# The last head's contraction, its row sums and the output tiles of an attention and feed-forward kernel

## The chip, the cores and the metric

The kernel runs on the 8 cores of one Trainium2 chip. Each core works on 256 of the 2048 tokens and holds all keys; nothing passes between cores. The metric is the device time of the slowest core in microseconds (us), the median of several runs. Engines: TensorE (PE in the profile; PEld are its weight loads), VectorE (DVE), ScalarE (ACT), GpSimd (POOL) and SyncE (SP), which issues most transfers. A "q" behind an engine's name (SPq) is its sequencer, which issues transfers and waits.

## The reference

One layer: attention with 8 heads over a low-rank latent, a residual sum and layer norm, a gated feed-forward block, and again a residual sum and layer norm.

```python
q = concat(c_q @ W_UQ + b_UQ, c_q @ W_QR + b_QR)      # 8 heads, 128 + 32 wide
k = concat(c_kv @ W_UK + b_UK, h @ W_KR + b_KR)
attn = softmax(q @ k.T / sqrt(160))
o = attn @ v                                          # v = c_kv @ W_UV + b_UV
x = layernorm(x + concat_heads(o) @ W_O + b_O)
h = silu(x @ w_gate.T * s) * (x @ w_up.T * s)
x = layernorm(x + h @ w_down.T * s)
```

All in float32, x is 2048 x 128, the latent 32 wide, the hidden layer 384.

## The kernel before, in words

A core's 256 queries are two tiles of 128 tokens (`TT`), its 2048 keys 16 tiles of 128 (`KT`). A head goes through four steps (`STEPS`), each with four key tiles; the 32 steps are numbered g = 0 to 31 (`NG`), so the last head has steps 28 to 31. In a step TensorE forms the scores, transposed (keys on the partitions, 256 queries along the free dimension), with two products per key tile (L750, L751) into one of two PSUM tiles. ScalarE takes the exponential of the whole step at once, 128 x 1024, into one of eight buffers `p_f` (L438). The softmax's row maximum is subtracted inside the product; VectorE has found it a head earlier (L472), from score pieces that TensorE computes for that alone (L714).

For the row sums the exponentials of a step are added up before TensorE sees them: a half sum `p_half` (128 x 512, the four key tiles become two; L341 on GpSimd), then a fold `p_fold` (128 x 256; L350). GpSimd does this for steps 0 to 29. The last two steps are VectorE's (`last_halves` L600, `last_folds` L607), in the order half 30, fold 30, half 31, fold 31; behind them VectorE adds head 6's output (`add_context`, L519) and takes head 7's reciprocals (L503).

The contraction uses the array as four quarters of 32 columns that work side by side, each writing 32 partitions of PSUM. Values are 32 wide, so a product of 16 key tiles with the exponentials (`keys_times_values`, L759) goes round the quarters: key tile kt to quarter kt mod 3, key tile 15 to quarter 3. A float32 product is two passes in the trace. The four quarters hold partial sums of one context vector; they are never added, since the projection that follows has its weights `wvo` (value weights times output weights) repeated in each quarter's 32 rows. `sum_of` (L766) multiplies a fold with a block of ones (128 x 32) in quarter 3, `SUM` = 96 being its first partition, and so gives the row sums. For heads 0 to 6 they stand in columns 256 to 511 of the context's PSUM bank, one ScalarE copy (L418) fetches both, and SP moves the sums by two small transfers to a column per query (L272), whose reciprocal VectorE takes (L506).

The last head has no time for that. Its sums go to another bank (`bank(5)`); `last_context` copies the context when all value products are done (L423), and then the sums when the last `sum_of` is done (L425). `project_context` (L822) multiplies the context with `wvo`, two tiles, and behind it (L829) a row of sums with a single one, which turns it into a column beside the 128 columns of the product. Order on TensorE at the end: projection of head 6, `last_contract`, projection of head 7, eleven warm-up products without use (`warm`), then the transposes of the normed rows and the feed-forward block.

The queues are in order. TensorE, VectorE, ScalarE, GpSimd and SP each run a list written by hand, with waits on semaphores (`pe.wait_ge(fold_ok, n)`). At the end SP waits for the second norm's first and second tile (`norm_ok`) and issues one output transfer for each (L282), then waits until both have landed.

Of the kernel before, what the change touches and what calls it, by code (L numbers as in the profile page):

```python
# [16 lines left out]
def attention_ffn(nc, x, xT, latw, qw, wqr, vw, ffw, out):  # L17
# [7 lines left out]
    P = 128  # L25
    T, D = x.shape
# [52 lines left out]
    with ctx:  # L79
# [9 lines left out]
        def views(t, *shapes):  # L89
# [47 lines left out]
        wvo = sb("wvo", [P, HEADS, D])  # L137
# [49 lines left out]
        half_ok, fold_ok, last_half, last_fold, ones_ok, sum_out = (  # L187
            sem(n) for n in ("half_ok", "fold_ok", "last_half", "last_fold", "ones_ok", "sum_out"))
        bias_ps, bias_ok, bias_sum = sem("bias_ps"), sem("bias_ok"), sem("bias_sum")
        den_in = [sem(f"den_in{n}") for n in range(2)]  # L190
# [40 lines left out]

        def sums_ps(hd):

            return (bank(5)[:, 0:T] if hd == HEADS - 1 else ctx_ps[:, T:2 * T])[SUM:P, :]
# [7 lines left out]
        def _(sp):  # L242
# [36 lines left out]
            for t in range(TT):  # L279

                sp.wait_ge(norm_ok, TT + t + 1)
                sp.dma_start(out_v[:, t, :], resid[:, t, :]).then_inc(out_ok, 16)  # L282
# [80 lines left out]
        def _(act):  # L363
# [56 lines left out]
            def last_context():  # L420

                act.wait_ge(pv_ok, HEADS)
                nc.scalar.copy(ctx_sb[:, HEADS - 1, 0:T], ctx_ps[:, 0:T]).then_inc(ctx_ok, 1)  # L423
                act.wait_ge(ones_ok, HEADS)
                nc.scalar.copy(ctx_sb[SUM:P, HEADS - 1, T:2 * T], sums_ps(HEADS - 1)).then_inc(sum_out, 1)  # L425
# [35 lines left out]
            for k in range(HT):  # L461
                act.wait_ge(gate_ok, k + 1)
                nc.scalar.activation(sil[:, k, :], bank(2 * k)[:, 0:T], ACT.Silu, scale=WSCALE).then_inc(sil_ok, 1)

        @block.vector
        def _(dve):
# [75 lines left out]
            nc.vector.memset(per_row[:, :], 1.0 / R).then_inc(filled, 1)  # L542
            nc.vector.memset(k_lo1[FEAT:FEAT + 1, :].bitcast(F32), -0.5).then_inc(filled, 1)
# [13 lines left out]
            for g, (hd, s) in enumerate(STEP):  # L557
# [81 lines left out]
        def _(pe):  # L639
# [122 lines left out]
            def sum_of(g):  # L762


                s = STEP[g][1]
                return nc.tensor.matmul(sums_ps(STEP[g][0]), ones[:, :], p_fold[g % NF][:, :],  # L766
                                        start=(s == 0), stop=(s == STEPS - 1), skip_group_check=True)
# [23 lines left out]
            def last_contract():  # L791

                pe.wait_ge(ctx_ok, HEADS - 1)
                pe.wait_ge(piece_max, PIECES)
                hd, g = HEADS - 1, NG - STEPS
                pe.wait_ge(pf_ok, g + 2)
                for kt in range(6):
                    keys_times_values(hd, kt)
                    if kt == 4:

                        pe.wait_ge(fold_ok, g + 1)
                        sum_of(g)
                pe.wait_ge(pf_ok, g + 3)
                for kt in range(6, 12):
                    keys_times_values(hd, kt)
                    if kt == 8:

                        pe.wait_ge(fold_ok, g + 2)
                        sum_of(g + 1)
                pe.wait_ge(pf_ok, g + 4)  # L810
                for kt in range(12, KT):
                    last = keys_times_values(hd, kt)
                last.then_inc(pv_ok, 1)
                for n in range(2):
                    pe.wait_ge(last_fold, n + 1)
                    last = sum_of(g + 2 + n)
                last.then_inc(ones_ok, 1)

            def project_context(hd):
                pe.wait_ge(ctx_ok, hd + 1)  # L820
                for t in range(TT):
                    last = nc.tensor.matmul(outp(hd, t)[:, 0:D], ctx_sb[:, hd, t * P:(t + 1) * P], wvo[:, hd, :],  # L822
                                            start=True, stop=True)
                    if hd < HEADS - 1:
                        last.then_inc(outp_ok, 1)
                if hd == HEADS - 1:
                    pe.wait_ge(sum_out, 1)
                    for t in range(TT):
                        nc.tensor.matmul(outp(hd, t)[:, D:OC], ctx_sb[SUM:SUM + 1, hd, T + t * P:T + (t + 1) * P],  # L829
                                         ones[SUM:SUM + 1, 0:1], start=True, stop=True).then_inc(outp_ok, 1)  # L830
# [48 lines left out]
            pe.wait_ge(filled, 3)  # L879
# [133 lines left out]
```

## Time and profile before

| | us |
|---|---|
| median of 3 runs | 108.99 (108.98 to 109.0) |
| the profiled execution | 109.46 |
| its span, slowest core (core 5) | 107.7 |
| span of the other cores | 106.1 to 107.4 |
| TensorE busy | 99.1 (92%) |
| GpSimd busy | 73.9 (69%) |
| VectorE busy | 66.2 (62%) |
| ScalarE busy | 55.2 (51%) |

The span runs from the first to the last instruction of the core; about 1.8 us of the execution's time lie around it. Busy time is a sum over a whole engine. The last 16 us of the span are what the change touches: until about 91 the loop over the heads, then the last head's contraction, its projection, the first norm, the feed-forward block, the second norm and the output transfers.

### The profile page before, as it was taken

How to read it: one execution, taken by the hardware profiler on the slowest of the kernel's cores; microseconds unless marked ns; L12 is line 12 of the kernel's file. 1: busy time of each engine (PE TensorE's matmuls, PEld its weight loads, DVE VectorE, ACT ScalarE, POOL GpSimd, SP SyncE). 2: the span in 40 equal slices, each digit the busy share in tenths (PEclk: the TensorE clock that was granted, in tenths of full speed). 3: DMA queues.
4: the chain of work that ended last, by engine and by line, in shares of the span. 5: the costliest groups of instructions: out<-in, count | busy, mean ns of one | idle time of the engine just before them, and what ended most of it. 6: DMA issues, size and time to landing. Idle time of an engine off the chain costs nothing.

```text
span 107.7 us, 2320 instructions; the slowest of 8 cores (106.1 to 107.7 us)
## 1 busy us (share of the span) xinstructions
PE 99.1 (92%) x867; PEld 70.8 (66%) x867; DVE 66.2 (62%) x157; ACT 55.2 (51%) x81; POOL 73.9 (69%) x86
## 2 busy tenths in 40 slices
PE   6969999999999999999999999999999999997920
PEld 2334546865897797688688868958877859562910
DVE  5201969396978489479668947958870021955551
ACT  3225763672476387566357628535644847911400
POOL 2026359908999979969978997996999899302020
PEclk9999999999999999999999999999999999999999
DMA  2999710010000000000000000001000000000001
GB/s 46 196 275 307 270 32 6 0 31 0 0 0 6 0 0 9 0 1 0 3 4 6 0 0 0 6 0 1 0 6 0 0 0 0 6 0 0 0 3 49
DMA packets 5983, 3.41 MB, mean 32 GB/s; under 512 B 4273, under 2 KB 5011, under 8 KB 5972
## 3 DMA queue, kind: packets, MB, share of 16 engines
q1 hardware_dynamic: 5784, 2.96, 11.6%
q10 hardware_dynamic: 188, 0.30, 0.9%
q8 instruction: 7, 0.11, 0.4%
q14 instruction: 4, 0.03, 0.1%
HBM read 2.88 MB, written 0.13 MB: 28 GB/s over the span
## 4 chain that ended last, share of the span: by engine, by line
PE 78%; issue 7%; DMA 6%; DVE 4%; ACT 1%; POOLq 1%; POOL 1%; SPq 0%; DVEq 0%
PE mscore L714 18%; PE ctx_ps L759 17%; PE score L750 14%; PE score L751 14%; DMA xT_sb<-in_xT 6%; PE score L650 3%; PE misc L822 3%; DVE mx_part L472 2%; PE ctx_ps L672 2%; PE misc L657 2%; PE score L664 1%; ACT p_f L438 1%; PE mscore L766 1%; POOLq L79 1%; POOL rstd L360 1%
## 5 line engine op out<-in xcount | busy, mean ns | idle before, releaser
L472 DVE TENSOR_REDUCE mx_part<-mscore 128x1 f32<-128x512 f32 x64 | 41.2, 686 | 14.3 <-PE mscore L714 13.8
L341 POOL TENSOR_TENSOR p_half<-p_f 128x512 f32<-128x512 f32 x30 | 39.1, 1304 | 4.1 <-ACT p_f L438 4.1
L438 ACT ACTIVATE p_f<-score 128x1024 f32<-128x1024 f32 x32 | 32.7, 1027 | 18.0 <-PE score L751 17.6
L750 PE MATMUL score<-q_hl,k_hi 128*128 128x256 f32 x128 | 32.5, 286 | 0.3 <-ACT p_f L438 0.3
L751 PE MATMUL score<-q_hm,k_lo 65*128 65x256 f32 x128 | 32.1, 284 | 0.0
L714 PE MATMUL mscore<-k_hi,q_hh 128*128 128x512 f32 x64 | 25.5, 447 | 0.6
L750 PEld LDWEIGHTS score<-q_hl,k_hi 128*128 128x128 f32 x128 | 24.4, 191 | 1.8 <-issue 1.2
L751 PEld LDWEIGHTS score<-q_hm,k_lo 65*128 65x128 f32 x128 | 24.4, 191 | 0.8
L350 POOL TENSOR_TENSOR p_fold<-p_half 128x256 f32<-128x256 f32 x30 | 22.3, 745 | 2.3
L759 PE MATMUL ctx_ps<-p_f,vals 128*32 128x256 f32 x256 | 18.9, 382 | 0.0
L714 PEld LDWEIGHTS mscore<-k_hi,q_hh 128*128 128x128 f32 x64 | 11.4, 188 | 9.7 <-issue 8.9
L759 PEld LDWEIGHTS ctx_ps<-p_f,vals 128*32 128x32 f32 x256 | 9.3, 109 | 6.1
L766 PE MATMUL ctx_ps<-p_fold,ones 128*32 128x256 f32 x56 | 13.2, 379 | 0.0
L418 ACT COPY ctx_sb<-ctx_ps 128x512 f32<-128x512 f32 x7 | 4.1, 587 | 10.8 <-PE ctx_ps L766 10.8
L360 POOL TENSOR_TENSOR rstd<-veps,mhalf 128x2 f32<-128x2 f32 x2 | 1.4, 700 | 10.8 <-DVE veps L534 10.8
L642 PE MATMUL mscore<-busy_w 128*128 128x512 bf16 x22 | 7.3, 498 | 1.1 <-DVE per_row L542 1.1
L491 DVE TENSOR_TENSOR q_hl<-misc,q_hh 64x256 fp32r<-64x256 f32 x8 | 3.4, 427 | 7.3 <-ACT q_hh L378 7.1
L298 POOL TENSOR_TENSOR k_lo<-k_f,k_hi 64x512 fp32r<-64x512 f32 x4 | 5.0, 1266 | 3.0 <-ACT k_f L373 3.0
L766 PEld LDWEIGHTS ctx_ps<-p_fold,ones 128*32 128x32 f32 x56 | 6.2, 110 | 0.0
L519 DVE SCALAR_TENSOR_TENSOR resid<-misc,rden,resid 128x128 f32<-128x128 f32 x14 | 4.3, 347 | 2.3 <-PE misc L822 1.5
L642 PEld LDWEIGHTS mscore<-busy_w 128*128 128x128 bf16 x22 | 2.5, 120 | 4.6 <-issue 2.5
L314 POOL COPY wq<-wqr_sb 33x256 f32<-33x256 f32 x2 | 0.7, 391 | 5.5 <-DMA wqr_sb<-in_wqr 5.5
(108 smaller groups left out, 93.1 us busy)
## 6 DMA issues: line engine op xcount, KB each, us to landing
xT_sb<-in_xT SPq DMA_DIRECT2D x4, 256.0 KB, 6.8
vw_sb<-in_vw SPq DMA_DIRECT2D x1, 708.0 KB, 8.8
wint<-in_ffw SPq DMA_DIRECT2D x1, 576.0 KB, 9.9
qw_sb<-in_qw ACTq DMA_DIRECT2D x1, 264.0 KB, 3.6
q_hm<-shift SPq DMA_DIRECT2D x14, 0.5 KB, 2.0
den<-ctx_sb SPq DMA_DIRECT2D x14, 0.5 KB, 2.0
resid<-in_x SPq DMA_DIRECT2D x1, 128.0 KB, 8.9
out<-resid SPq DMA_DIRECT2D x2, 64.0 KB, 1.6
```

Of the source, the lines that this page charges most:

```text
L298: nc.gpsimd.tensor_tensor(k_lo1[0:FEAT, chunk(c)], k_f[:, chunk(c)], k_hi2[0:FEAT, chunk(c)], ALU.subtract).then_inc(klo_ok, 1)
L341: nc.gpsimd.tensor_tensor(p_half[g % 4][:, :], p_f[g % NP][:, 0:2 * T], p_f[g % NP][:, 2 * T:4 * T], ALU.add).then_inc(half_ok, 1)
L350: nc.gpsimd.tensor_tensor(p_fold[g % NF][:, :], p_half[g % 4][:, 0:T], p_half[g % 4][:, T:2 * T], ALU.add).then_inc(fold_ok, 1)
L438: nc.scalar.activation(p_f[g % NP][:, :], score[g % 2][:, :], ACT.Exp, scale=SCALE).then_inc(pf_ok, 1)
L472: nc.vector.reduce_max(mx_part[:, hd * TT + t, c:c + 1], bank(4 + n % 2), AX.X).then_inc(piece_max, 1)
L519: nc.vector.scalar_tensor_tensor(out=resid[:, t, :], in0=outp(hd, t)[:, 0:D], scalar=rden[:, n:n + 1], in1=resid[:, t, :], op0=ALU.mult, o ...
L642: nc.tensor.matmul(dst, busy_w[:, :], busy_w[:, 0:1].to_broadcast([P, CH]), start=True, stop=True)
L714: nc.tensor.matmul(bank(4 + n % 2), q_hh[:, tile * P:(tile + 1) * P], k_hi2[:, chunk(c)], start=True, stop=True).then_inc(piece_ok, 1)
L750: nc.tensor.matmul(o, k_hi2[:, kt], q_hl[:, head_cols(hd)], start=True, stop=False)
L751: last = nc.tensor.matmul(o, k_lo1[:, kt], q_hm[:, head_cols(hd)], start=False, stop=True)
L759: return nc.tensor.matmul(ctx_ps[q * R:(q + 1) * R, 0:T], vals[:, kt, :], p_f[g % NP][:, a * T:(a + 1) * T], start=(kt < VG - 1 or kt == K ...
L766: return nc.tensor.matmul(sums_ps(STEP[g][0]), ones[:, :], p_fold[g % NF][:, :], start=(s == 0), stop=(s == STEPS - 1), skip_group_check=True)
```

## The change

- The stationary operand of the last head's sums is one column of ones instead of 32, and its result one partition, number 96, of the same PSUM columns as the context. So the context stands on partitions 0 to 95 in three quarters (key tile 15 goes to quarter 0) and the sums on partition 96.
- Step 30 is no longer folded: TensorE multiplies both halves of its half sum with the column of ones. VectorE's order becomes half 30, half 31, fold 31. The fold of step 31 is the last thing that TensorE takes, behind the value product of key tile 15.
- ScalarE makes one copy of partitions 0 to 96, when everything is there.
- `wvo` gets one more column. On partition 96 the last head's weights are set to zero and the new column to one, elsewhere the new column is zero; so one product over 97 partitions gives 128 columns of output and the sums in the 129th. Three memsets on VectorE do this: the column at the start, partition 96 at step 8 (`2 * STEPS`).
- The projection of head 6 moves behind `last_contract`. The wait for the last maximum ahead of the contraction goes, as `bank(5)` is no longer written there.
- The second output tile is issued by ScalarE's queue.

```diff
-        wvo = sb("wvo", [P, HEADS, D])
+        wvo_sb = sb("wvo", [P, HEADS * D + 1])
+        wvo = wvo_sb[:, 0:HEADS * D].rearrange("p (h d) -> p h d", h=HEADS)
...
-            for t in range(TT):
-
-                sp.wait_ge(norm_ok, TT + t + 1)
-                sp.dma_start(out_v[:, t, :], resid[:, t, :]).then_inc(out_ok, 16)
+
+            sp.wait_ge(norm_ok, TT + 1)
+            sp.dma_start(out_v[:, 0, :], resid[:, 0, :]).then_inc(out_ok, 16)
...
                 act.wait_ge(pv_ok, HEADS)
-                nc.scalar.copy(ctx_sb[:, HEADS - 1, 0:T], ctx_ps[:, 0:T]).then_inc(ctx_ok, 1)
                 act.wait_ge(ones_ok, HEADS)
-                nc.scalar.copy(ctx_sb[SUM:P, HEADS - 1, T:2 * T], sums_ps(HEADS - 1)).then_inc(sum_out, 1)
+                nc.scalar.copy(ctx_sb[0:SUM + 1, HEADS - 1, 0:T], ctx_ps[0:SUM + 1, 0:T]).then_inc(ctx_ok, 1)
...
+            act.wait_ge(norm_ok, 2 * TT)
+            act.dma_start(out_v[:, 1, :], resid[:, 1, :]).then_inc(out_ok, 16)
...
+            nc.vector.memset(wvo_sb[:, HEADS * D:], 0.0).then_inc(filled, 1)
...
+                if g == 2 * STEPS:
+
+                    dve.wait_ge(wvo_ok, 2)
+                    dve.wait_ge(filled, 4)
+                    nc.vector.memset(wvo_sb[SUM:SUM + 1, (HEADS - 1) * D:HEADS * D], 0.0).then_inc(last_ok, 1)
+                    nc.vector.memset(wvo_sb[SUM:SUM + 1, HEADS * D:], 1.0).then_inc(last_ok, 1)
...
-                dve.wait_ge(last_half, g - NG + 3)
+                dve.wait_ge(last_half, 2)
...
             last_halves(NG - 2)
-            last_folds(NG - 2)
             last_halves(NG - 1)
             last_folds(NG - 1)
...
+                def sum_row(part, start, stop):
+                    return nc.tensor.matmul(ctx_ps[SUM:SUM + 1, 0:T], ones[:, 0:1], part,
+                                            start=start, stop=stop, skip_group_check=True)
+
+                pe.wait_ge(ctx_ok, hd)
                 pe.wait_ge(pf_ok, g + 2)
+                pe.wait_ge(fold_ok, g + 1)
+                values_of(0, 3)
+                sum_row(p_fold[g % NF][:, :], True, False)
+                values_of(3, 3)
                 pe.wait_ge(pf_ok, g + 3)
+                values_of(6, 3)
+                pe.wait_ge(last_half, 1)
+                sum_row(p_half[(g + 2) % 4][:, 0:T], False, False)
+                values_of(9, 3)
+                sum_row(p_half[(g + 2) % 4][:, T:2 * T], False, False)
                 pe.wait_ge(pf_ok, g + 4)
+                values_of(12, 3)
+                pe.wait_ge(fold_ok, g + 2)
+                sum_row(p_fold[(g + 1) % NF][:, :], False, False)
+                values_of(15, 1).then_inc(pv_ok, 1)
+                pe.wait_ge(last_fold, 1)
+                sum_row(p_fold[(g + 3) % NF][:, :], False, True).then_inc(ones_ok, 1)
...
+                        pe.wait_ge(last_ok, 2)
+                        nc.tensor.matmul(outp(hd, t), ctx_sb[0:SUM + 1, hd, t * P:(t + 1) * P],
+                                         wvo_sb[0:SUM + 1, hd * D:(hd + 1) * D + 1],
+                                         start=True, stop=True).then_inc(outp_ok, 1)
...
+            last_contract()
+
             pe.wait_ge(added, (HEADS - 2) * TT)
             project_context(HEADS - 2)
-            last_contract()
             project_context(HEADS - 1)
```

## Rows read from the trace of the kernel before

**Rows 1.** The page's second part: TensorE's granted clock in 40 slices.

```profile
PEclk9999999999999999999999999999999999999999
```

**Rows 2.** Chain that ended last, the last head's end: start us, us, what.

```profile
93.80 0.77 PE mscore L766 x4
...
95.78 0.07 DVE rden L503
```

**Rows 3.** Timeline of ScalarE, GpSimd, VectorE: start us, us, what, count [idle before].

```profile
91.10 1.03 ACT L438 ACTIVATE p_f<-score 128x1024 f32<-128x1024 f32 x1
...
90.13 1.28 POOL L341 TENSOR_TENSOR p_half<-p_f 128x512 f32<-128x512 f32 x1
91.49 1.07 POOL L350 TENSOR_TENSOR p_fold<-p_half 128x256 f32<-128x256 f32 x1
...
91.20 0.76 DVE L600 TENSOR_TENSOR p_half<-p_f 128x512 f32<-128x512 f32 x1 [3.85 <-ACT p_f L438]
92.00 0.84 DVE L607 TENSOR_TENSOR p_fold<-p_half 128x256 f32<-128x256 f32 x1
92.76 0.68 DVE L600 TENSOR_TENSOR p_half<-p_f 128x512 f32<-128x512 f32 x1
93.48 0.42 DVE L607 TENSOR_TENSOR p_fold<-p_half 128x256 f32<-128x256 f32 x1
...
94.01 0.61 DVE L519 SCALAR_TENSOR_TENSOR resid<-misc,rden,resid 128x128 f32<-128x128 f32 x2
```

**Rows 4.** Timeline of TensorE and ScalarE, last head's contraction and projection.

```profile
90.90 0.61 PE L822 MATMUL misc<-wvo,ctx_sb 128*128 128x128 f32 x4
...
91.44 0.42 PE L759 MATMUL ctx_ps<-p_f,vals 128*32 128x256 f32 x3
...
93.95 0.62 PE L766 MATMUL mscore<-p_fold,ones 128*32 128x256 f32 x2
...
94.61 0.37 ACT L425 COPY ctx_sb<-mscore 32x256 f32<-32x256 f32 x1 [0.36 <-PE mscore L766]
...
94.50 0.71 PE L822 MATMUL score<-wvo,ctx_sb 128*128 128x128 f32 x4
95.14 0.60 PE L829 MATMUL score<-ones,ctx_sb 1*128 1x1 f32 x4
```

**Rows 5.** Line L350, all its instructions: min/median/max ns, first and last start.

```profile
L350 POOL TENSOR_TENSOR p_fold<-p_half x30: 723/734/1068, 26.9 to 91.5; 128x256 f32<-128x256 f32 x30
```

**Rows 6.** Timeline of TensorE, end of the first head's contraction.

```profile
35.03 0.39 PE L759 MATMUL ctx_ps<-p_f,vals 128*32 128x256 f32 x3
...
35.24 0.39 PE L759 MATMUL ctx_ps<-p_f,vals 128*32 128x256 f32 x3
35.27 0.38 PE L766 MATMUL ctx_ps<-p_fold,ones 128*32 128x256 f32 x1
```

**Rows 7.** Timeline around the places of the memsets.

```profile
1.50 1.76 DVE L543 MEMSET k_lo<- 1x2048 f32 x1 [0.50 <-issue]
...
40.75 0.43 DVE L491 TENSOR_TENSOR q_hl<-misc,q_hh 64x256 fp32r<-64x256 f32 x1
...
41.94 0.27 PE L822 MATMUL misc<-wvo,ctx_sb 128*128 128x128 f32 x1
```

**Rows 8.** VectorE and SP; windows (DMA share, GB/s last); landing of L282.

```profile
105.09 0.34 DVE L538 TENSOR_SCALAR resid<-resid,mv,rstd 128x128 f32<-128x128 f32 x1
...
105.20 0.36 SPq L282 DMA_DIRECT2D out<-resid  x1
...
105.61 0.42 SPq L282 DMA_DIRECT2D out<-resid  x1
...
106.00:106.42 0.42, 0.00 (x0) 0.00 (x0) 0.00 (x0) 0.00 (x0) 0.00 (x0) 1.00 0.54 156
106.42:106.90 0.48, 0.00 (x0) 0.00 (x0) 0.00 (x0) 0.00 (x0) 0.00 (x0) 1.00 0.47 137
DMA to landing us min/median/max: 1.6/1.6/1.6
```

More of the change, by code:

```diff
@@ L186, in attention_ffn @@
         score_ok, pf_ok, pv_ok = sem("score_ok"), sem("pf_ok"), sem("pv_ok")
-        half_ok, fold_ok, last_half, last_fold, ones_ok, sum_out = (
-            sem(n) for n in ("half_ok", "fold_ok", "last_half", "last_fold", "ones_ok", "sum_out"))
+        half_ok, fold_ok, last_half, last_fold, ones_ok = (
+            sem(n) for n in ("half_ok", "fold_ok", "last_half", "last_fold", "ones_ok"))
         bias_ps, bias_ok, bias_sum = sem("bias_ps"), sem("bias_ok"), sem("bias_sum")
+        last_ok = sem("last_ok")
         den_in = [sem(f"den_in{n}") for n in range(2)]
@@ L230, in outp @@
             return bank(t)[:, 0:OC] if hd == HEADS - 1 else misc[:, t * 2 * P:t * 2 * P + OC]
-        def sums_ps(hd):
-            return (bank(5)[:, 0:T] if hd == HEADS - 1 else ctx_ps[:, T:2 * T])[SUM:P, :]
         bias_out = ctx_ps[:, 0:D]
@@ L765, in sum_of @@
                 s = STEP[g][1]
-                return nc.tensor.matmul(sums_ps(STEP[g][0]), ones[:, :], p_fold[g % NF][:, :],
+                return nc.tensor.matmul(ctx_ps[SUM:P, T:2 * T], ones[:, :], p_fold[g % NF][:, :],
                                         start=(s == 0), stop=(s == STEPS - 1), skip_group_check=True)
@@ L791, in last_contract @@
             def last_contract():
-                pe.wait_ge(ctx_ok, HEADS - 1)
-                pe.wait_ge(piece_max, PIECES)
                 hd, g = HEADS - 1, NG - STEPS
-                pe.wait_ge(pf_ok, g + 2)
[L797 to L802, printed above, removed]
-                pe.wait_ge(pf_ok, g + 3)
[L804 to L809, printed above, removed]
@@ L810, in last_contract, with values_of @@
-                pe.wait_ge(pf_ok, g + 4)
[L811 to L817, printed above, removed]
+                def values_of(first, count):
+                    for kt in range(first, first + count):
+                        q = kt % (VG - 1)
+                        last = nc.tensor.matmul(ctx_ps[q * R:(q + 1) * R, 0:T], vals[:, kt, :],
+                                                p_f[(g + kt // A) % NP][:, (kt % A) * T:(kt % A + 1) * T],
+                                                start=(kt < VG - 1), stop=(kt > KT - VG), skip_group_check=True)
+                    return last
@@ L821, in project_context @@
                 for t in range(TT):
-                    last = nc.tensor.matmul(outp(hd, t)[:, 0:D], ctx_sb[:, hd, t * P:(t + 1) * P], wvo[:, hd, :],
-                                            start=True, stop=True)
                     if hd < HEADS - 1:
[L825 to L830, printed above, removed]
+                        nc.tensor.matmul(outp(hd, t)[:, 0:D], ctx_sb[:, hd, t * P:(t + 1) * P], wvo[:, hd, :],
+                                         start=True, stop=True).then_inc(outp_ok, 1)
+                    else:
+                        pe.wait_ge(last_ok, 2)
+                        nc.tensor.matmul(outp(hd, t), ctx_sb[0:SUM + 1, hd, t * P:(t + 1) * P],
+                                         wvo_sb[0:SUM + 1, hd * D:(hd + 1) * D + 1],
+                                         start=True, stop=True).then_inc(outp_ok, 1)
             pe.wait_ge(in_qw, 16)
@@ L877, in _ @@
             warm(bank(0), WARM_ROW)
-            pe.wait_ge(filled, 3)
+            pe.wait_ge(filled, 4)
             scores(0)
```

## The prediction

> **What bounds the kernel now.** I read the page first: TensorE's granted clock is at its upper level, 2.4 GHz, in all 40 slices of the span of 107.7 us [rows 1], so no term below has to be corrected for it. The change touches nothing that recurs in the eight heads but three fills, so what counts is the end of the program, where one chain runs and little lies beside it. The chain of waits names its links there [rows 2]: the value products of the last head, then the row-sum product L766 (0.77 us), the output product L822, four small passes of L829 that bring the sums over, and VectorE's reciprocals at 95.78. A link of this chain that gets shorter shortens the kernel by as much, if nothing else is late.
>
> The timeline then says what the row sums wait for. ACT's last exponential ends at 92.13 (91.10 + 1.03). VectorE forms both last half sums and folds: half 91.20 to 91.96, fold 92.00 to 92.84, half 92.76 to 93.44, fold 93.48 to 93.90 [rows 3]. TensorE starts the last sum product at 93.95 and ends it at 94.57, ScalarE copies it from 94.61 to 94.98, L829 runs from 95.14 to 95.74 [rows 4]. So the end is set by VectorE's chain. The value products, which keep a pace of their own, are worked out below.
>
> Times here are of the profiled execution: 109.46 us, a span of 107.7 and 1.8 around it; the median of the runs shown is 108.99. I take the difference in the span and subtract it from the median.
>
> **VectorE's chain.** The fold of the last step but one goes: its halves are summed by TensorE itself. If that were all, the last half would start when its input is there, at 92.13 + 0.03 = 92.16, instead of 92.76. But look at the durations [rows 3]. The same half takes 0.76 us beside GpSimd and 0.68 alone; the same fold 0.84 and 0.42; GpSimd's fold 1.07, of which the 30 have a median of 0.734 [rows 5]. Taken as a late start, each loss ends at the same place: VectorE's half began at 91.28, 0.13 before GpSimd's half ended (91.41); GpSimd's fold at 91.83, 0.13 before VectorE's half ended; VectorE's fold at 92.42, 0.14 before GpSimd's fold ended (92.56). One always stands still for the other. In the new order VectorE's half is ready at 92.16 while GpSimd's fold, whose times don't change, works until 92.42. So it begins in effect at 92.42, takes 0.68, ends at 93.10; the fold starts 0.03 later and takes 0.42 (GpSimd is done): 93.55 instead of 93.90, a gain of 0.35.
>
> The Trainium skill, "SBUF — State Buffer", section "Who interferes with whom", has this as a rule that speaks against this change: a VectorE instruction with two SBUF inputs and a GpSimd instruction that reads SBUF hold one shared port by turns, whole instructions long. By that rule the time is the forecast's 108.61, and the trace agrees with its three late starts; without it the gain on this step would be 0.52 instead of 0.35, and the time that of rival (A).
>
> **TensorE until the last sum.** The project of head 6 (four L822 passes, 90.90 to 91.51) moves behind the contraction. The contraction started at 91.44, 0.20 after the last of them: 0.11 of streaming and 0.09 for the change from the full array to quarters [rows 4]; it now starts behind the scores at about 90.99. Within a quarter passes follow each other every 0.216 us (35.03 and 35.24, here to three places) [rows 6], and the first of a contraction after 0.24. Three quarters now take 16 products: quarter 0 gets six, 12 passes, the last starting at 90.99 + 0.24 + 10 x 0.216 = 93.39 and ending at 93.77. The inputs are there earlier: the last two exponentials at about 91.15, as ScalarE then starts the last, and at 92.13, for products that start at about 91.9 and 92.7, VectorE's half at 91.96 for sums placed before a product at 92.3, GpSimd's fold at 92.56 before product 15 at 93.2. Quarter 3 holds five sum products, 10 passes, fewer than quarter 0. The last sum starts behind product 15, so TensorE could take it at 93.4; VectorE offers it at 93.60. VectorE still bounds, with 0.2 to spare. The single-column stationary operand (128 x 1) has no counterpart in a quarter; I price it like the 128x32 form, to which it is nearest; no gain lies below that, since a pass lasts as long as its 256 moving columns and the loads run beside it, and the upper end is a rival.
>
> The last sum ends 0.67 behind the fold, as before (93.90 to 94.57): 94.22.
>
> **One copy, one product.** ScalarE's copy of 97 partitions and 256 elements takes 0.37, like the 32 partitions now [rows 4]; the lanes work side by side, so the bounds are that and, if they didn't, a few hundredths more. It starts 0.04 later, 94.26 to 94.63. The first copy ran off the path; its going is worth nothing. TensorE follows 0.16 behind (94.98 to 95.14): 94.80. Now the whole product stands here: four passes took 0.71 where they followed a change of mode (94.50 to 95.21), against 0.60 for L829. Bounds: 0.61, the four passes of head 6, to 0.80, if the 129th column and the odd width cost something; I take 0.71. It ends at 95.51, and VectorE's reciprocals start 0.04 later, at 95.55 instead of 95.78: **a gain of 0.23**.
>
> Beside it: head 6's product now runs behind the last sum. That frees the quarters at about 93.84 + 0.22, plus 0.09 for the change: 94.15 to 94.86, inside ScalarE's copy but for its drain; it stops taking the array at about 94.70, before 94.80. VectorE's two additions for head 6, 0.61 together [rows 3], then run from 94.90 to 95.51. They were long done; now they end 0.04 before the reciprocals may start. This is the thinnest cover of the change: each 0.1 that head 6's product comes later costs 0.1.
>
> **The fills.** Three memsets on VectorE. The one of 128x1 lies at the start, ahead of L543, which ends at 3.26; both are first needed by the scores, whose first fold starts at 26.9 [rows 5, 7]. The two of one partition stand at the third head's first step, ahead of L491 at 40.75. The memset of 1x2048 took 1.76, or 0.86 ns an element, so the two cost at least 0.11, and hardly more than the 0.43 of L491 with its 256 columns; I estimate 0.2. Queued behind are L491, which TensorE needs for the output product at 41.94 and which ends at 41.18, so 0.76 in reserve [rows 7]; and maxima whose next users on TensorE stand behind the second head's contraction. Cost nothing; 0.2 if that cover failed. The wait for them on TensorE comes 50 us later.
>
> **The second output tile.** VectorE ends the second tile at 105.43. SP issued it only at 105.61, since the first issue held SP from 105.20 to 105.56 (plus 0.05) [rows 8]. ScalarE is idle and issues some 0.03 behind VectorE, the distance at which it starts its copy behind TensorE: 105.46, **a gain of 0.15**. The transfer lands 1.6 us after its issue. The packets of the two stand at 106.00 to 106.42 and 106.42 to 106.90, at half of the DMA engines' time each, so they may overlap by 0.1 without filling them. Bounds: nothing (the DMA engines take them one behind the other) to 0.18. ScalarE's drain at the end waits for its issue, done by about 106.3, before the landing at 107.1. SP's first issue is not touched.
>
> **Sum.** 0.23 + 0.15 = 0.38 us. 109.46 becomes 109.08, the median 108.99 becomes 108.61.
>
> **The rivals.**
> (A) The two engines don't block each other at this place. VectorE's half starts at 92.16, takes 0.76 at most, fold done at 93.38, last sum started at 93.43, just behind product 15; everything is 0.17 earlier: 108.44. For it: the overlap is 0.25 us only. Against it: three late starts of the same kind.
> (B) The landing gains nothing, as the two transfers share the 16 engines: 0.23 alone, 108.76. For it: both transfers already stand back to back. Against: neither fills the engines.
> (C) Head 6's additions come on the path, because the copy back to the full array, or the weights of head 6's product, take 0.1 to 0.2 more than I gave: about 108.78. For it: 0.04 of cover. Against: every term has its row.
> (D) Slower: the single-column sums don't share the array with the quarters' products. Each of the four in the contraction would then cost its two passes, 0.43, and two changes of 0.09: 0.61. Four push the end of the contraction from 93.39 to 95.83, and the last sum follows: about 2.2 later than VectorE's offer, so 108.61 + 2.2 = 110.8. It decides from the point where a sum costs more than 0.15 by itself, as 4 x 0.15 eats the spare 0.2 and the gain of 0.38. For it: no quarter of this trace holds a single-column operand. Against: the same row sum with 32 columns starts 0.03 behind three value passes [rows 6].
>
> **How the numbers follow.** Forecast 0.60, (A) 0.13, (B) 0.11, (C) 0.10, (D) 0.06. The forecast's own range is 108.45 to 108.8, from the bounds of the product (+0.1, -0.1) and of the output (+0.15, -0.03). The range for 8 in 10 runs from 108.35, which takes in (A), to 108.92, which takes in (B) and (C) with a margin; (D) is left out. 0.2% of the time, 0.22 us, is about what can be told from no change: the forecast and (A) lie beyond it almost wholly, (B) and (C) on its edge, half each. Faster: 0.57 + 0.13 + 0.10 = 0.80; same: 0.03 + 0.11 = 0.14; slower 0.06.
>
> **What would show it.** VectorE's last half of about 0.93 us instead of 0.68, beginning 0.03 behind the exponential: the block is there; 0.68 to 0.76 would be (A). Last sum ended 0.35 earlier counted from the last exponential. ScalarE's one copy, then L822-like passes over 0.7 us, reciprocals at 3.42 us after the exponential's end (3.65 now). VectorE's additions of head 6 ending at or just before the reciprocals; if the reciprocals follow them without a gap, (C). The two landings less than 0.47 us apart. Value passes that start 0.2 apart right through the single-column sums, else (D). I am wrong if the reciprocals come later than 3.6 us after the last exponential, or if the time before it has changed by over 0.1 us.

## The result and the profile after

The changed kernel takes 108.62 us (median of 18 runs) against 109.00 for the kernel before on the same chips: a ratio of 0.9963, 95% interval 0.9949 to 0.9977, so 0.40 us less (0.25 to 0.56). (The medians differ by 0.38; the ratios, here and below, are of runs in the chip's faster state, and one of 112.9 us of the kernel before isn't in it.) Forecast were 108.61 and 0.38. The profiled execution took 108.93 us with a span of 107.1 on core 7, from which the rows below come.

The page's first part and the clock are close to those of the kernel before: TensorE is busy for 93% of the span and its granted clock is at the upper level in every slice but the last, in which the program ends.

```profile
PE 99.3 (93%) x865; PEld 70.9 (66%) x865; DVE 65.9 (62%) x159; ACT 54.7 (51%) x80; POOL 73.8 (69%) x86
...
PEclk9999999999999999999999999999999999999997
```

The timeline of the last head answers to [rows 3, 4]. Columns: start, us, then engine, line, operation, tiles, count, and in brackets the idle time before and what ended it.

```profile
90.92 0.42 PE L803 MATMUL ctx_ps<-p_f,vals 128*32 128x256 f32 x3
...
91.44 1.07 POOL L347 TENSOR_TENSOR p_fold<-p_half 128x256 f32<-128x256 f32 x1
92.08 0.98 DVE L606 TENSOR_TENSOR p_half<-p_f 128x512 f32<-128x512 f32 x1 [0.17 <-ACT p_f L434]
93.09 0.43 DVE L613 TENSOR_TENSOR p_fold<-p_half 128x256 f32<-128x256 f32 x1
93.10 0.59 PE L803 MATMUL ctx_ps<-p_f,vals 128*32 128x256 f32 x2
93.57 0.59 PE L809 MATMUL ctx_ps<-p_fold,ones 128*1 128x256 f32 x2
94.09 0.71 PE L836 MATMUL misc<-wvo,ctx_sb 128*128 128x128 f32 x4
94.25 0.37 ACT L421 COPY ctx_sb<-ctx_ps 97x256 f32<-97x256 f32 x1 [0.69 <-PE ctx_ps L809]
94.68 0.71 PE L841 MATMUL score<-wvo,ctx_sb 97*128 97x129 f32 x4
94.90 0.61 DVE L518 SCALAR_TENSOR_TENSOR resid<-misc,rden,resid 128x128 f32<-128x128 f32 x2 [1.31 <-issue]
95.43 0.23 DVE L502 RECIPROCAL rden<-score 128x1 f32<-128x1 f32 x2
```

The last exponential ends at 92.05. VectorE's last half starts 0.03 behind it and takes 0.98 us instead of 0.68 [rows 3]; GpSimd's fold runs beside it until 92.51. The last sum starts at 93.57, behind the fold and not behind the value passes, whose last starts at about 93.31. One copy and one product follow. Head 6's product (L836) stands between last sum and last product, and VectorE's additions for it (L518) stand directly ahead of the reciprocals (L502), which begin 0.08 before the additions' recorded end (95.43 and 95.51): the records of neighbours on VectorE overlap, so what counts below is the spacing of two starts.

The chain of waits now names the same links [rows 2]: start, us, what.

```profile
93.69 0.47 PE ctx_ps L809 x2
94.16 0.64 PE misc L836 x4
94.81 0.38 PE score L841 x2
95.18 0.33 DVE resid L518
95.52 0.15 DVE rden L502
```

It shows head 6's product and additions on the path. A chain follows the order on an engine as well as waits, so this alone doesn't say that they hold anything up; e3 and e8 below test it.

For the comparisons I give every event of the last head in us after the end of the last exponential, as the median of the eight cores of the profiled execution; these are worked out from the timelines, one core each. "Sum start" is the first pass of the last row sum.

| | before | after | e1 | e3 | e4 | e6 | e8 | e9 |
|---|---|---|---|---|---|---|---|---|
| last half, duration | 0.68 | 0.98 | 0.68 | 0.97 | 0.69 | 0.98 | 0.98 | 0.69 |
| last fold ends | 1.77 | 1.47 | 1.80 | 1.46 | 1.18 | 1.47 | 1.47 | 1.18 |
| last value pass starts | 1.29 | 1.27 | 1.27 | 1.71 | 1.27 | 1.27 | 1.27 | 1.27 |
| sum start | 1.82 | 1.52 | 1.85 | 1.51 | 1.24 | 1.52 | 1.52 | 1.24 |
| copy starts | 2.48 | 2.21 | 2.54 | 2.23 | 1.92 | 2.15 | 2.21 | 1.87 |
| last product starts | - | 2.63 | 2.96 | 2.65 | 2.35 | 2.60 | 2.63 | 2.31 |
| head 6's additions end | 2.49 | 3.46 | 3.79 | 2.18 | 3.18 | 3.46 | 3.46 | 3.18 |
| reciprocals start | 3.65 | 3.38 | 3.71 | 3.40 | 3.10 | 3.77 | 3.51 | 3.09 |
| exponential to end of span | 15.52 | 15.09 | 15.39 | 15.11 | 14.79 | 15.48 | 15.20 | 14.79 |

Of the gain of 0.43 us behind the last exponential, 0.27 lies ahead of the reciprocals and 0.16 at the output; between them nothing has changed (9.64 and 9.66 us from the reciprocals to the end of the second normalization). Ahead of it, from the start of the second head's last exponential, the last one ahead of the fills, to the end of the last, it takes 53.12 us before and 53.09 after.

The end answers to [rows 8]. VectorE, then the two issues, now on two queues; then windows of the two transfers (the last two columns: DMA share, GB/s).

```profile
104.75 0.34 DVE L537 TENSOR_SCALAR resid<-resid,mv,rstd 128x128 f32<-128x128 f32 x1
...
104.86 0.36 SPq L279 DMA_DIRECT2D out<-resid  x1
105.12 0.37 ACTq L462 DMA_DIRECT2D out<-resid  x1
...
105.70:106.10 0.40, 0.00 (x0) 0.00 (x0) 0.00 (x0) 0.00 (x0) 0.00 (x0) 0.92 0.75 219
106.10:106.60 0.50, 0.00 (x0) 0.00 (x0) 0.00 (x0) 0.00 (x0) 0.00 (x0) 0.50 0.30 84
```

ACT's issue stands 0.03 behind VectorE's end (105.09), SP's stood 0.18 behind it. The share rises from 0.54 to 0.75 in the first window, at whose end the packets of both queues run side by side for 0.15 us (the first queue's from 105.66 to 106.11, the second's from 105.96), and the landings are 0.28 apart instead of 0.48.

### The profile page after: what moved, and what is told of

The parts are those of the page before. It is cut to its first block, busy times and chain, and to the rows that moved or that the text cites. A ratio compares the mean times of both kernels' runs of the same rounds, so it can differ in the third digit from the quotient of the medians.

```text
span 107.1 us, 2319 instructions; the slowest of 8 cores (106.2 to 107.1 us)
## 1 busy us (share of the span) xinstructions
PE 99.3 (93%) x865; PEld 70.9 (66%) x865; DVE 65.9 (62%) x159; ACT 54.7 (51%) x80; POOL 73.8 (69%) x86
## 4 chain that ended last, share of the span: by engine, by line
PE 78%; issue 7%; DMA 6%; DVE 4%; ACT 1%; POOLq 1%; POOL 1%; SPq 0%; DVEq 0%
PE mscore L719 18%; PE ctx_ps L764 15%; PE score L755 15%; PE score L756 14%; DMA xT_sb<-in_xT 6%; PE misc L836 3%; PE score L655 3%; DVE mx_part L471 2%; PE ctx_ps L677 2%; PE misc L662 2%; PE ctx_ps L803 1%; PE ctx_ps L809 1%; PE score L669 1%; ACT p_f L434 1%; POOLq L79 1%
## 5 line engine op out<-in xcount | busy, mean ns | idle before, releaser
L764 PE MATMUL ctx_ps<-p_f,vals 128*32 128x256 f32 x224 | 16.5, 382 | 0.0
L764 PEld LDWEIGHTS ctx_ps<-p_f,vals 128*32 128x32 f32 x224 | 8.0, 109 | 5.6
L490 DVE TENSOR_TENSOR q_hl<-misc,q_hh 64x256 fp32r<-64x256 f32 x8 | 3.4, 427 | 7.2 <-ACT q_hh L375 7.0
L518 DVE SCALAR_TENSOR_TENSOR resid<-misc,rden,resid 128x128 f32<-128x128 f32 x14 | 4.3, 347 | 3.5 <-PE misc L836 1.5
```

Of the source, the lines that this page charges most:

```text
L518: nc.vector.scalar_tensor_tensor(out=resid[:, t, :], in0=outp(hd, t)[:, 0:D], scalar=rden[:, n:n + 1], in1=resid[:, t, :], op0=ALU.mult, o ...
L764: return nc.tensor.matmul(ctx_ps[q * R:(q + 1) * R, 0:T], vals[:, kt, :], p_f[g % NP][:, a * T:(a + 1) * T], start=(kt < VG - 1 or kt == K ...
```

## The experiments

All start from the changed kernel. Ratios are to the kernel before, with 95% intervals.

**e1: the fold of the last step but one back on VectorE.**

```
-                dve.wait_ge(last_half, 2)
+                dve.wait_ge(last_half, g - NG + 3)
...
+            last_folds(NG - 2)
...
-                sum_row(p_half[(g + 2) % 4][:, 0:T], False, False)
-                sum_row(p_half[(g + 2) % 4][:, T:2 * T], False, False)
+                sum_row(p_fold[(g + 2) % NF][:, :], False, False)   # behind product 15
```

> The changed kernel with step 30 folded again on VectorE (half 30, fold 30, half 31, fold 31) and one single-column sum of that fold instead of two of its halves; all else as changed. Theory (VectorE's chain bounds the last sum): VectorE's last fold ends 1.77 us after the last exponential, as in the kernel before, instead of 1.47, so the reciprocals of head 7 stand 3.68 us after it instead of 3.38 and the time is 0.30 above the changed kernel, about 108.92, ratio to before 0.999. Rival (the value products, or head 6's additions on VectorE, bound the end): nothing or under 0.1 is lost, ratio 0.9965.

Measured: 108.86 us, 0.9997 (0.9980 to 1.0013). VectorE's timeline is that of before again:

```profile
91.88 0.84 DVE L613 TENSOR_TENSOR p_fold<-p_half 128x256 f32<-128x256 f32 x1
92.64 0.68 DVE L606 TENSOR_TENSOR p_half<-p_f 128x512 f32<-128x512 f32 x1
93.35 0.42 DVE L613 TENSOR_TENSOR p_fold<-p_half 128x256 f32<-128x256 f32 x1
```

The reciprocals come at 3.71, 0.33 later than in the changed kernel. The new order of VectorE is worth that, and it pays for all that stands behind it.

**e2: both output tiles issued by SP.**

```
-            sp.wait_ge(norm_ok, TT + 1)
-            sp.dma_start(out_v[:, 0, :], resid[:, 0, :]).then_inc(out_ok, 16)
+            for t in range(TT):
+                sp.wait_ge(norm_ok, TT + t + 1)
+                sp.dma_start(out_v[:, t, :], resid[:, t, :]).then_inc(out_ok, 16)
...
-            act.wait_ge(norm_ok, 2 * TT)
-            act.dma_start(out_v[:, 1, :], resid[:, 1, :]).then_inc(out_ok, 16)
```

> The changed kernel with both output tiles issued by SP again. Theory: the second issue stands behind the first, 0.18 after VectorE's second tile instead of 0.03; from VectorE's last instruction to the end of the span 2.23 us instead of 2.05; 0.18 above the changed kernel, ratio 0.998. Rival (the two transfers share the DMA engines, so that an earlier issue lands no earlier): 2.05 in both, ratio 0.9965.

Measured: 108.66 us, 0.9980 (0.9962 to 0.9998). From the end of the second normalization to the end of the span it takes 2.22 us, as before (2.22), against 2.06 in the changed kernel and 2.03 to 2.06 in the other runs that issue on two queues. SP works on the two issues for 0.83 us in a row:

```profile
104.36 0.83 SPq L281 DMA_DIRECT2D out<-resid  x2
```

So the second queue is worth 0.16 to 0.19 us at the end, and rival (B) falls. The intervals of the ratios overlap; this verdict rests on the stage.

**e3: head 6's product ahead of the last contraction again.**

```
-            last_contract()
             project_context(HEADS - 2)
+            last_contract()
             project_context(HEADS - 1)
```

> The changed kernel with head 6's output product ahead of the contraction again. Theory: the contraction starts 0.45 us later, so its last product and not VectorE's fold now sets the last sum: first pass of the last sum 1.75 us after the last exponential instead of 1.52, and TensorE, no longer busy when ScalarE's copy ends, starts head 7's product 0.16 behind it instead of 0.05. Reciprocals at 3.38 + 0.23 + 0.11 = 3.72 us after the last exponential, 0.34 above the changed kernel, ratio about 0.9995. Rival (head 6's two additions on VectorE bound the reciprocals in the changed kernel, and the value products have more slack than reckoned): with the additions done early the reciprocals come earlier, at 3.38 or before, ratio 0.9965 or below.

Measured: 108.50 us, 0.9947 (0.9929 to 0.9965), and reciprocals at 3.40, not 3.72. This expectation missed. The contraction did start 0.45 later, and the last value pass with it (1.71 instead of 1.27), but the last sum did not follow:

```profile
93.32 0.38 PE L809 MATMUL ctx_ps<-p_fold,ones 128*1 128x256 f32 x1
93.52 0.38 PE L803 MATMUL ctx_ps<-p_f,vals 128*32 128x256 f32 x1
93.53 0.38 PE L809 MATMUL ctx_ps<-p_fold,ones 128*1 128x256 f32 x1
94.03 0.37 ACT L421 COPY ctx_sb<-ctx_ps 97x256 f32<-97x256 f32 x1 [0.71 <-PE ctx_ps L809]
94.46 0.71 PE L841 MATMUL score<-wvo,ctx_sb 97*128 97x129 f32 x4 [0.55 <-ACT ctx_sb L421]
```

The first pass of the last sum (93.32) starts 0.20 ahead of the last value pass (93.52), although it stands behind it in the program: the quarter that holds the sums doesn't wait for quarter 0, which is still working through its queue. So the sum comes when VectorE's fold is there, 0.05 to 0.06 behind its end in every column of the table, and the earlier start of the contraction is worth almost nothing: 0.02 in the reciprocals (3.40 against 3.38). It can't come much later, though. The copy waits for the value products too, and the last of their passes ends 2.09 us after the exponential here, against 2.11 for the last sum. Nor does head 6's product cost anything in the changed kernel behind the last sum: TensorE starts the last product 0.05 to 0.06 behind the copy's end here, where the array has been idle for 0.55 us, and in the changed kernel (94.62 to 94.68), where it has just finished head 6.

**e4: one more fold taken off GpSimd.** The two halves of the last step but two are summed by TensorE, so GpSimd doesn't work beside VectorE's last half.

```
-                fold(g)
+                if g < NG - 3:
+                    fold(g)
...
                 pe.wait_ge(pf_ok, g + 3)
+                pe.wait_ge(half_ok, g + 2)
+                sum_row(p_half[(g + 1) % 4][:, 0:T], False, False)
                 values_of(6, 3)
...
+                sum_row(p_half[(g + 1) % 4][:, T:2 * T], False, False)
...
-                pe.wait_ge(fold_ok, g + 2)
-                sum_row(p_fold[(g + 1) % NF][:, :], False, False)
```

> The changed kernel with step 29 no longer folded on GpSimd: TensorE multiplies both halves of its half sum, as with step 30; GpSimd works on nothing while VectorE forms its last half. Theory (one engine stands still for the other): VectorE's last half takes 0.68 us instead of 0.98 and starts at the same place, its fold ends 1.17 us after the last exponential instead of 1.47; the last sum starts at 1.27 (then just behind the value products), reciprocals at 3.10 instead of 3.38; 0.28 below the changed kernel, 108.34, ratio 0.994. Rival (the long half is not GpSimd's doing): the last half still takes 0.98 and nothing changes, ratio 0.9965. Second rival (the fuller sum quarter, 12 passes, delays the last sum): half 0.68, but the last sum starts at 1.5, ratio 0.9965.

Measured: 108.23 us, 0.9926 (0.9909 to 0.9943).

```profile
91.74 0.69 DVE L607 TENSOR_TENSOR p_half<-p_f 128x512 f32<-128x512 f32 x1 [0.17 <-ACT p_f L435]
92.47 0.42 DVE L614 TENSOR_TENSOR p_fold<-p_half 128x256 f32<-128x256 f32 x1
92.95 0.38 PE L810 MATMUL ctx_ps<-p_fold,ones 128*1 128x256 f32 x1
```

The half takes 0.69 instead of 0.98, everything behind it is 0.28 earlier, and the end of the span 0.30. What stretched the half in the changed kernel is GpSimd's fold beside it. TensorE does one pass pair more for it and loses nothing, as quarter 3 has room. This version beats both kernels.

**e5: row sums with 32 columns instead of one.**

```
-                    return nc.tensor.matmul(ctx_ps[SUM:SUM + 1, 0:T], ones[:, 0:1], part,
+                    return nc.tensor.matmul(ctx_ps[SUM:P, 0:T], ones[:, :], part,
```

> The changed kernel with 32 columns of ones instead of one, so that the sums fill partitions 96 to 127; only partition 96 is used behind them. Theory (a single-column operand shares the array like a quarter's): nothing changes, first pass of the last sum 1.52 us after the last exponential, reciprocals at 3.38, ratio to before 0.9963. Rival (the single column costs something against 32, or saves its shorter weight load): last sum or reciprocals differ by over 0.03 us.

Measured: 108.47 us, 0.9955 (0.9937 to 0.9973); reciprocals at 3.40 against 3.38. Value passes start every 0.216 us in both. The single column shares the array like the 32, so rival (D) falls; the 0.02 that it gains lies in the last sum (from sum start to its end 0.62 against 0.59).

**e6: two copies and two products again**, in the new order. The sums go into a bank of their own, one row; it is copied by itself and brought over by four small products.

```
-                nc.scalar.copy(ctx_sb[0:SUM + 1, HEADS - 1, 0:T], ctx_ps[0:SUM + 1, 0:T])
+                nc.scalar.copy(ctx_sb[0:SUM, HEADS - 1, 0:T], ctx_ps[0:SUM, 0:T])     # behind pv_ok
+                nc.scalar.copy(ctx_sb[SUM:SUM + 1, HEADS - 1, T:2 * T], bank(5)[SUM:SUM + 1, 0:T])
...
-                        nc.tensor.matmul(outp(hd, t), ctx_sb[0:SUM + 1, hd, t * P:(t + 1) * P],
+                        nc.tensor.matmul(outp(hd, t)[:, 0:D], ctx_sb[0:SUM, hd, t * P:(t + 1) * P],
...
+                        nc.tensor.matmul(outp(hd, t)[:, D:OC], ctx_sb[SUM:SUM + 1, hd, T + t * P:T + (t + 1) * P],
```

> The changed kernel with the two copies and two products back: sums in a bank of their own, context copied when the value products are done and multiplied with its weights over 96 partitions, the sums copied and turned by the small products behind it. Theory (the chain runs through TensorE's changes of form, each 0.09, and through products queued in order): head 6's product holds TensorE until 2.6 us after the last exponential, head 7's four passes until about 3.0, then the small ones, 0.09 for the change and 0.60: reciprocals at 3.73 to 3.80 instead of 3.38, 0.35 to 0.4 above the changed kernel, ratio 0.9995. Rival (one copy and one product are worth nothing, since the small products are 0.11 shorter than the large): 3.38, ratio 0.9963.

Measured: 108.99 us, 0.9993 (0.9979 to 1.0006); reciprocals at 3.77.

```profile
93.28 0.37 ACT L421 COPY ctx_sb<-ctx_ps 96x256 f32<-96x256 f32 x1 [0.17 <-PE ctx_ps L805]
93.65 0.71 PE L839 MATMUL misc<-wvo,ctx_sb 128*128 128x128 f32 x4
93.75 0.36 ACT L423 COPY ctx_sb<-mscore 1x256 f32<-1x256 f32 x1
94.19 0.61 PE L844 MATMUL score<-wvo,ctx_sb 96*128 96x128 f32 x4
94.73 0.60 PE L849 MATMUL score<-ones,ctx_sb 1*128 1x1 f32 x4
95.37 0.23 DVE L504 RECIPROCAL rden<-score 128x1 f32<-128x1 f32 x2 [0.31 <-PE score L849]
```

With head 6's product behind the last sum, the last head's product waits for it (94.19, though its copy was done at 93.65), and the small products wait for that. Given the new order, one copy and one product are worth 0.39 us. The rows price the change from one product to the other as well: the small products start 0.205 behind the last pass of L844, where passes of 128 columns follow each other every 0.11, and the copy that they read was done 0.6 before.

**e7: four more fills on VectorE at the place of the two** (each 1x128, into a tile that nothing reads).

```
                 if g == 2 * STEPS:
...
+                    for n in range(4):
+                        nc.vector.memset(spare[SUM:SUM + 1, n * D:(n + 1) * D], 0.0)
```

> The changed kernel with four more memsets of 1x128 at step 8 on VectorE, which nobody uses. Theory (this place has 0.76 us in reserve): each takes 0.11 to 0.17 us, the five together 0.6 to 0.8, TensorE's output product of head 0 starts where it did, and the time stays, ratio 0.9963. Rival (no cover): the time grows by what they take, ratio 1.002.

Measured: 108.99 us, 0.9990 (0.9976 to 1.0004). This expectation missed too. The four fills take 0.56 us (40.45 to 41.01), the kernel's own two 0.22 behind them, and L491 ends at 41.66, 0.05 before head 0's product starts:

```profile
40.45 0.59 DVE L581 MEMSET spare<- 1x128 f32 x4
41.01 0.17 DVE L582 MEMSET wvo<- 1x128 f32 x1
...
41.23 0.43 DVE L491 TENSOR_TENSOR q_hl<-misc,q_hh 64x256 fp32r<-64x256 f32 x1
...
41.46 0.28 PE L759 MATMUL score<-q_hm,k_lo 65*128 65x256 f32 x1
41.71 0.71 PE L839 MATMUL misc<-wvo,ctx_sb 128*128 128x128 f32 x4
```

The same product in the changed kernel:

```profile
41.88 0.61 PE L836 MATMUL misc<-wvo,ctx_sb 128*128 128x128 f32 x4
```

That product starts 0.25 behind the last score pass (41.46 to 41.71). In the changed kernel it is 0.12 (41.76 to 41.88), with L490 ended 0.49 before it (41.39). So what was left of the reserve there is some 0.45, when 0.04 is counted for the way from VectorE to TensorE, and 0.56 is more than that by 0.11. Measured on all cores, from the start of the second head's last exponential to the product it takes 3.06 us against 2.93, and to the end of the last exponential 53.33 against 53.09. The rest of that 0.23 lies in the product itself: its four passes take 0.71 instead of 0.61, as the second starts 0.21 behind the first and not 0.11. 0.13 and 0.10 are the 0.23, and it is all lost by the exponential of step 10. There is a second loss, far from the place: in the feed-forward, VectorE's third gating product starts 0.17 us behind its input on all cores (rows of it stand with e10), where it starts 0.03 behind it in the changed kernel, and the time from the reciprocals to the end of the second normalization is 9.79 instead of 9.66.

**e8: one operation more between head 6's additions and the reciprocals**, to see whether there is any slack.

```
             add_context(HEADS - 2)
+            nc.vector.tensor_scalar(spare[:, :], bias_sb[:, :], 2.0, None, ALU.mult)
             denominators(HEADS - 1)
```

> The changed kernel with one unused 128x128 operation on VectorE between head 6's additions and head 7's reciprocals, some 0.2 to 0.3 us. Theory (in the changed kernel the additions of head 6 and the product of head 7 end together, so that VectorE has no slack there): the reciprocals come later by the full spacing of the operation, at 3.60 to 3.65 us after the last exponential instead of 3.38, and the time grows by the same 0.22 to 0.27, ratio 0.9985. Rival (VectorE has 0.1 or more of slack there): reciprocals at 3.55 or before.

Measured: 108.71 us, 0.9977 (0.9964 to 0.9990).

```profile
94.69 0.61 DVE L519 SCALAR_TENSOR_TENSOR resid<-misc,rden,resid 128x128 f32<-128x128 f32 x2 [1.31 <-issue]
95.22 0.22 DVE L622 TENSOR_SCALAR spare<-bias_sb 128x128 f32<-128x128 f32 x1
95.35 0.23 DVE L503 RECIPROCAL rden<-score 128x1 f32<-128x1 f32 x2
```

The reciprocals start at 3.51, 0.127 later than in the changed kernel, and 0.13 is what the added operation takes of the engine's order (95.22 to 95.35; its 0.22 overlap the next). The expectation missed the size: it had taken 0.22 to 0.27 for the spacing, so that 3.51 lies on the rival's side of its limit of 3.55, and that limit decides nothing. The spacing does. The reciprocals start 0.532 behind the first of the two additions in the changed kernel, and 0.526 in e9 below, where nothing else holds them; so the slack is under 0.01. The added operation pays in full: head 6's additions and the last product are ready at the same time.

**e9: e4 without the copy's wait for the value passes** (the wait for the sums stands behind the same passes).

```
                 act.wait_ge(pv_ok, HEADS)   # removed
                 act.wait_ge(ones_ok, HEADS)
```

> The version with step 29's halves summed on TensorE, and besides ScalarE's last copy waits for the last sum alone, no longer also for the value products (they stand ahead of it in TensorE's queue). Theory: ScalarE looked at two semaphores one after the other, which cost 0.05 us (copy 0.09 behind the last sum instead of 0.04); copy at 1.87 us after the last exponential instead of 1.92, reciprocals at 3.05 instead of 3.10, time 0.05 below that version and 0.33 below the changed kernel, ratio to before 0.992. Rival (the second wait costs nothing, the 0.09 is the end of the products): 3.10, ratio 0.9926.

Measured: 108.26 us, 0.9922 (0.9906 to 0.9937).

```profile
93.70 0.37 ACT L421 COPY ctx_sb<-ctx_ps 97x256 f32<-97x256 f32 x1 [0.35 <-PE ctx_ps L809]
94.14 0.70 PE L842 MATMUL score<-wvo,ctx_sb 97*128 97x129 f32 x4
94.40 0.61 DVE L518 SCALAR_TENSOR_TENSOR resid<-misc,rden,resid 128x128 f32<-128x128 f32 x2 [1.31 <-issue]
94.92 0.22 DVE L502 RECIPROCAL rden<-score 128x1 f32<-128x1 f32 x2
```

The copy starts 0.05 earlier, as expected, but the reciprocals come at 3.094 instead of 3.099, not at 3.05 as expected. They now follow head 6's additions without a gap: the tie of e8 has become a bound. Those additions stand behind head 6's product, whose place behind the last sum does cost something here; this version with that product ahead of the contraction was not run. The times of e4 and e9 can't be told apart.

**e10: the four fills of e7, 13 steps later**, where VectorE isn't waited for.

```
+                if g == 5 * STEPS + 1:
+                    for n in range(4):
+                        nc.vector.memset(spare[SUM:SUM + 1, n * D:(n + 1) * D], 0.0)
```

> The changed kernel with four unused memsets of 1x128 on VectorE, as before, but at step 21, behind which VectorE waits 1.4 us. Open is why four memsets at step 8 made the third gating product of the feed-forward block start 0.17 us behind its input instead of 0.03. Theory (it is VectorE's list that is longer, wherever): the reciprocals stay at 3.38 and nothing is lost at the place of the memsets, but the time from the reciprocals to the end of the second norm is 9.79 us again instead of 9.65; ratio 0.9976. Rival (something of step 8 itself): 9.65, ratio 0.9963.

Measured: 108.70 us, 0.9958 (0.9942 to 0.9973). The total missed the expected 0.9976 and can't be told from the changed kernel's; the stages of the trace show the expected loss. Nothing is lost where they stand (2.93 us from the second head's last exponential to head 0's product, 53.09 to the end of the last one, as in the changed kernel), but the second loss of e7 is there again (input ready at 100.65, VectorE at 100.83):

```profile
100.27 0.38 ACT L460 ACTIVATE sil<-mscore 128x256 f32<-128x256 f32 x1
100.83 0.42 DVE L639 SCALAR_TENSOR_TENSOR hid<-mscore,sil 128x256 f32<-128x256 f32 x1 [0.19 <-ACT sil L460]
```

So the place of the fills doesn't matter to it. Four more instructions bring it, the one more of e1 and of e8 doesn't (0.03 in both). What it is I can't say from these traces: no engine, transfer or wait stands in the gap. One thing moves with the length of VectorE's list: an 8 KB packet that the trace marks "instruction" starts 1.05 us behind that input in the kernel before (157 instructions on VectorE), 0.97 in the changed kernel (159), 0.90 and 0.95 in e1 and e8 (160) and 0.83 in e7 and e10 (163). That it holds the engine is not shown.

## Why the prediction came out

The total is within 0.01 us of the median, and that is luck: one step of the reasoning failed, and the errors of its terms, up to 0.11 each, cancel.

- **VectorE's chain: right.** The late half was forecast at 0.93 and took 0.98. It began in effect 0.13 before GpSimd's fold ended, as forecast, but that fold ended 0.46 behind the exponential instead of 0.43. VectorE's fold ended 0.30 earlier behind the exponential (forecast 0.35, less 0.05). The rule of the Trainium skill, "SBUF — State Buffer", section "Who interferes with whom", holds in this trace: 0.98 beside GpSimd's fold, 0.69 without it (e4). Rival (A) falls.
- **TensorE until the last sum: the reason was wrong, the result not.** The contraction starts 0.45 earlier and runs at the forecast pace. But the step "the last sum starts behind product 15" failed: quarters queue apart (e3). VectorE bounds with head 6 in its old place too: there the contraction's last pass ends just before the last sum does, so the 0.45 gained buys 0.02. The last sum ended 0.65 behind the fold, forecast 0.67; the single column gives 0.02 (e5).
- **The copy: mis-sized.** Forecast 0.04 behind the last sum, measured 0.09. With one wait less it is 0.04 (e9): the wait for the value products costs 0.05 though it is met 0.18 before the last sum ends, and I had read the distance from a copy with one wait.
- **The product behind the copy: mis-sized, the other way.** Forecast 0.16, measured 0.05. The 0.16 of before was L829 behind L822, a change of the array's form, not the time from a copy to a product: in e6 the small products have the same distance to the passes before them with their copy long done. The 0.71 for the product itself is right, but not for the reason given, a change of form, as none stands ahead of it. The four passes took 0.70 to 0.71 wherever the product had to wait for its input (the changed kernel, e3, e9, head 0's in e7), and behind a change of form (head 6's), and 0.61 where neither stood ahead (L844 in e6). As head 0's product, 128 by 128, takes 0.71 too when it waits, the 129th column and the 97 rows cost nothing that shows.
- **Head 6's additions: the cover was thinner than forecast.** 0.04 was forecast, under 0.01 measured (e8). The additions start 0.09 behind head 6's product, where 0.04 was forecast; the reciprocals, which have one wait ahead of them and not three, start 0.04 behind theirs. That the reciprocals don't wait for the additions' recorded end makes up for it. With the last product earlier than forecast, the two paths meet. (C) came true as a tie, at no cost.
- **The fills: right.** Nothing is lost ahead of the last exponential (53.12 and 53.09). The two take 0.22 us of VectorE's order (40.74 to 40.96), forecast 0.2, of a reserve of 0.76, and e7 shows that the cover is real: 0.56 more is 0.13 too much.

```profile
40.74 0.17 DVE L579 MEMSET wvo<- 1x128 f32 x1
...
40.96 0.43 DVE L490 TENSOR_TENSOR q_hl<-misc,q_hh 64x256 fp32r<-64x256 f32 x1
```

- **The output: right.** 0.15 forecast, 0.16 in the changed kernel, 0.19 at most (e2).

The reciprocals came at 3.38 where 3.42 was forecast: +0.05 for the half, -0.02 for the sum, +0.05 for the copy's wait, -0.11 for the product; the sum of these is -0.03. The forecast's own range is added up wrongly: its bounds give 108.48 to 108.86, not 108.45 to 108.8. How much each part is worth, given the others: the order on VectorE 0.33 (e1), one copy and one product 0.39 (e6), the second queue 0.16 (e2), the place of head 6's product nothing (e3). They overlap, as the first two alone exceed the gain of 0.27 ahead of the reciprocals. With two copies and the new order (e6) the reciprocals come 0.12 later than in the kernel before, though the fold ends 0.30 earlier; the rows of e6 put this down to head 6's product in its new place, but two copies with that product in its old place were not run.

Open: what holds VectorE's gating product for 0.14 us when its program is four instructions longer (e7, e10), and why a product that waited for its input takes 0.10 more than one that didn't.

## What to carry to other kernels

Before you price a shorter chain on one engine, look whether its operations are stretched by a neighbour: an operation with two durations in one trace may have a partner, and taking the partner's work away (e4, 0.30 us of the span here) can be worth nearly as much as the change itself. Read a distance between two operations only from a pair with the same waits and the same form of operands; two of mine, read from pairs that were not alike, were off by 0.05 and 0.11. When two paths end together, test for slack by adding a known operation (e8) before you shorten one of them (e9).

## What was not expected of the hardware

- Passes in another quarter of the array run ahead of those before them in the program: a sum placed behind the last value product starts 0.20 us before its last pass (e3), and 0.03 before it in e4 (1.24 against 1.27).
- One wait more ahead of ScalarE's copy costs 0.05 us although it is met 0.18 us before the other (copy at 1.92 and 1.87, e4 and e9).
- A change from the 128-row product to the one-row product cost 0.09 us beyond the streaming (94.94 + 0.11 to 95.14 [rows 4]), and so did the change from 96 rows to one in e6; a 96-row or 97-row product behind a 128-row one follows its last pass after 0.11, without such a gap (e6, e9).
- A 128-column product of four passes takes 0.10 us more if it had to wait for its input (0.71 against 0.61, e7 and the changed kernel).
- Four small fills on VectorE, 30 or 60 us ahead, make one of its later operations start 0.14 us late on all cores (e7, e10).
